# Four-layer transformer on one core: five stages' layer norms take their reciprocal root on VectorE instead of ScalarE, and two stages place the next batch's projections later

### What does this kernel compute?

```python
def _layernorm(x, axis=-1, eps=1e-05):
    m = jnp.mean(x, axis=axis, keepdims=True)
    v = jnp.var(x, axis=axis, keepdims=True)
    return (x - m) / jnp.sqrt(v + eps)

x = _layernorm(x + L0_attn(x))   # 16 heads, relative position bias
x = _layernorm(x + L0_ffn(x))    # one ternary 128 x 128 matrix
x = _layernorm(x + L1_attn(x))   # gated linear attention
x = _layernorm(x + L1_ffn(x))    # 16 experts, top two
x = _layernorm(x + L2_attn(x))   # causal, 16 heads
x = _layernorm(x + L2_ffn(x))    # rotary attention, an affine norm, 8 experts, an affine norm
x = _layernorm(x + L3_attn(x))   # 16 heads of 64, an affine norm
x = _layernorm(x + L3_ffn(x))    # 8 experts, entmax gates
```

### What does the change do?

A new class `RootedNorm` replaces `Norm` in layer 0's attention, the ternary part, causal attention, rotary attention, the block experts of layer 2 and wide attention; linear attention and the other two expert stages keep `Norm`. A step `root` computes the reciprocal root on VectorE: a start value from the bits of the variance, then three Newton steps, 11 dependent instructions on 128x8 elements. ScalarE takes no part in these norms. The `scale` of 8 tiles becomes two steps of 4 in the first four places (wide attention had that already; the block experts and the ternary part's last batch keep one). In layer 0 all 14 steps that project the next batch move between the maxima of unit 2, one to every second step; in rotary attention the 16 steps begin in the middle of unit 1, one to every third.

```diff
+ROOT_START, ROOT_STEPS = 0x5F3759DF, 3
+
+
+class RootedNorm(Norm):
+
+
+
+    PER_ROOT = 2 + 3 * ROOT_STEPS
+
+    def __init__(self, st):
+        super().__init__(st)
+        self.square = st.sbuf("square", [P, NT])
+        self.rooted = st.sem("norm_rooted")
+
+    def root_on_dve(self, v, c):
+        nc, rooted, var, root, square = self.nc, self.rooted, self.std, self.rstd, self.square
+        bits = mybir.dt.int32
+        v.wait_ge(*self.mv_done.at(NT * (c + 1)))
+        nc.vector.tensor_scalar(var[:, :], self.mv[:, :, 1], LN_EPS, None, ALU.add).then_inc(*rooted.up())
+        v.wait_ge(*rooted.now())
+        nc.vector.tensor_scalar(root[:, :].bitcast(bits), var[:, :].bitcast(bits), -0.5,
+                                float(ROOT_START), ALU.mult, ALU.add).then_inc(*rooted.up())
+        for _ in range(ROOT_STEPS):
+            v.wait_ge(*rooted.now())
+            nc.vector.tensor_tensor(square[:, :], root[:, :], root[:, :], ALU.mult).then_inc(*rooted.up())
+            v.wait_ge(*rooted.now())
+            nc.vector.scalar_tensor_tensor(square[:, :], square[:, :], -0.5, var[:, :], ALU.mult,
+                                           ALU.mult).then_inc(*rooted.up())
+            v.wait_ge(*rooted.now())
+            nc.vector.scalar_tensor_tensor(root[:, :], square[:, :], 1.5, root[:, :], ALU.add,
+                                           ALU.mult).then_inc(*rooted.up())
+
+    def scale_on_dve(self, v, c, src, dst, part=None):
+        if part != 1:
+            v.wait_ge(*self.rooted.at(self.PER_ROOT * (c + 1)))
+        for i in range(NT) if part is None else range(part * NT // 2, (part + 1) * NT // 2):
+            self.nc.vector.tensor_scalar(dst[:, i, :], src[:, i, :], self.mv[:, i, 0:1],
+                                         self.rstd[:, i:i + 1], ALU.subtract,
+                                         ALU.mult).then_inc(*self.out_done.up())
...
-    rows, norm = Rows(st, 2), Norm(st)
+    rows, norm = Rows(st, 2), RootedNorm(st)
     GROUPS = H // GROUP
 
     def maxima(u):
         b, g = units[u]
         steps = heads.max_plan(u)
         steps[0] = ([("fill", 0)] if u == 0 else []) + steps[0]
-        if g in (1, 2) and b + 1 < nb:
+        if g == 2 and b + 1 < nb:
             more = [("turn_in", HALF * (b + 1) + i) for i in range(HALF)] + proj.plan(b + 1)
-            for i, step in enumerate(more[7 * (g - 1):7 * g]):
-                steps[2 + 4 * i] = [step] + steps[2 + 4 * i]
+            for i, step in enumerate(more):
+                steps[2 + 2 * i] = [step] + steps[2 + 2 * i]
         if u + 1 < len(units):
             steps[8] = [("fill", u + 1)] + steps[8]
         if u + 1 < GROUPS:
@@ -964,8 +1005,8 @@
         if g < GROUPS - 1:
             return []
         return [[("turn_ctx", 2 * b)], [("turn_ctx", 2 * b + 1)], [("rows", 2 * b)], [("rows", 2 * b + 1)],
-                [("stats", b)], [], [("scale", b)], [], [], [], [("turn", 2 * b)], [("turn", 2 * b + 1)],
-                []] + (
+                [("stats", b)], [("root", b)], [("scale", b, 0)], [("scale", b, 1)], [],
+                [("turn", 2 * b)], [("turn", 2 * b + 1)], []] + (
...
-                elif kind == "stats":
-                    norm.on_act(a, args[0])
...
-        return [[("t_rows", 2 * b)], [("t_rows", 2 * b + 1)], [("t_stats", b)], [], [("t_scale", b)], [],
-                [], [("t_turn", 2 * b)], [("t_turn", 2 * b + 1)]]
+        return [[("t_rows", 2 * b)], [("t_rows", 2 * b + 1)], [("t_stats", b)], [("t_root", b)],
+                [("t_scale", b, 0)], [("t_scale", b, 1)], [], [("t_turn", 2 * b)], [("t_turn", 2 * b + 1)]]
...
-            ("t_stats", nb - 1), ("silu", 0, 0), ("q_sum", 0), ("silu_z", 0), ("t_scale", nb - 1)]
+            ("t_stats", nb - 1), ("silu", 0, 0), ("q_sum", 0), ("silu_z", 0),
+            ("t_root", nb - 1), ("t_scale", nb - 1)]
...
-                    late += [[("add", b - 1)], [], [("stats", b - 1)], [], [("scale", b - 1)], [],
-                             [("turn", HALF * (b - 1))], [("turn", HALF * (b - 1) + 1)]]
+                    late += [[("add", b - 1)], [], [("stats", b - 1)], [("root", b - 1)],
+                             [("scale", b - 1, 0)], [("scale", b - 1, 1)], [("turn", HALF * (b - 1))], [("turn", HALF * (b - 1) + 1)]]
...
-        if g in (1, 2) and b + 1 < nb:
-            for i, step in enumerate(proj.plan(b + 1)[8 * (g - 1):8 * g]):
-                steps[2 + 4 * i] = [step] + steps[2 + 4 * i]
+        if b + 1 < nb:
+            for i, step in enumerate(proj.plan(b + 1)):
+                n = 48 + 3 * i
+                if n // 32 == g:
+                    steps[n % 32] = [step] + steps[n % 32]
...
-                [("stats", b)], [], [("scale", b)], [], [("affine", b)], [], [],
+                [("stats", b)], [("root", b)], [("scale", b, 0)], [("scale", b, 1)], [("affine", b)], [], [],
...
-        late = [("stats_1", b), ("scale_1", b), ("affine", b, 0), ("affine", b, 1), ("affine", b, 2),
-                ("stats_2", b), ("scale_2", b)] + [
+        late = [("stats_1", b), ("root_1", b), ("scale_1", b), ("affine", b, 0), ("affine", b, 1),
+                ("affine", b, 2), ("stats_2", b), ("root_2", b), ("scale_2", b)] + [
...
-        later.extend([("stats_1", b), ("scale_1", b, 0), ("scale_1", b, 1), ("affine", b, 0),
-                      ("affine", b, 1), ("affine", b, 2), ("stats_2", b), ("scale_2", b, 0),
-                      ("scale_2", b, 1)])
+        later.extend([("stats_1", b), ("root_1", b), ("scale_1", b, 0), ("scale_1", b, 1),
+                      ("affine", b, 0), ("affine", b, 1), ("affine", b, 2), ("stats_2", b),
+                      ("root_2", b), ("scale_2", b, 0), ("scale_2", b, 1)])
```

More of the change, by code:

```diff
@@ L1107, in _ @@
                     norm.stats_on_dve(v, b, x[:, b * NT:(b + 1) * NT, :])
+                elif kind == "root":
+                    norm.root_on_dve(v, args[0])
                 elif kind == "scale":
-                    tiles = slice(args[0] * NT, (args[0] + 1) * NT)
-                    norm.scale_on_dve(v, args[0], x[:, tiles, :], x[:, tiles, :])
+                    b, part = args
+                    tiles = slice(b * NT, (b + 1) * NT)
+                    norm.scale_on_dve(v, b, x[:, tiles, :], x[:, tiles, :], part)
                 elif kind in tern.KINDS:
-                    tern.on_dve(v, kind, *args, bank)
+                    tern.on_dve(v, kind, args[0], args[1:], bank)
         @block.scalar
@@ L1136, in _ @@
                 elif kind in tern.KINDS:
-                    tern.on_act(a, kind, *args, bank)
+                    tern.on_act(a, kind, args[0], bank)
         @block.gpsimd
@@ L1157 @@
     W_READY = 7
-    KINDS = ("t_rows", "t_turn", "t_stats", "t_scale")
+    KINDS = ("t_rows", "t_turn", "t_stats", "t_root", "t_scale")
     def __init__(self, core):
@@ L1168, in __init__ @@
         self.loaded, self.stepped, self.summed = st.sem("loaded"), st.sem("stepped"), st.sem("summed")
-        self.rows, self.norm, self.turn = Rows(st, 2), Norm(st), Turn(st)
+        self.rows, self.norm, self.turn = Rows(st, 2), RootedNorm(st), Turn(st)
     def plan(self, b):
-        return [[("t_rows", 2 * b)], [("t_rows", 2 * b + 1)], [("t_stats", b)], [], [("t_scale", b)], [],
-                [], [("t_turn", 2 * b)], [("t_turn", 2 * b + 1)]]
+        return [[("t_rows", 2 * b)], [("t_rows", 2 * b + 1)], [("t_stats", b)], [("t_root", b)],
+                [("t_scale", b, 0)], [("t_scale", b, 1)], [], [("t_turn", 2 * b)], [("t_turn", 2 * b + 1)]]
     def released(self):
@@ L1227, in turn_on_pe, with on_dve @@
         self.turn.on_pe(self.tiles_of(c), bank)
-    def on_dve(self, v, kind, n, bank):
+    def on_dve(self, v, kind, n, part, bank):
         if kind == "t_rows":
@@ L1234, in on_dve @@
             self.norm.stats_on_dve(v, n, self.batch_of(n))
+        elif kind == "t_root":
+            self.norm.root_on_dve(v, n)
         elif kind == "t_scale":
-            self.norm.scale_on_dve(v, n, self.batch_of(n), self.batch_of(n))
+            self.norm.scale_on_dve(v, n, self.batch_of(n), self.batch_of(n), *part)
     def on_act(self, a, kind, n, bank):
-        if kind == "t_stats":
-            self.norm.on_act(a, n)
-        elif kind == "t_turn":
+        if kind == "t_turn":
             self.turn.on_act(a, n, self.core.x_chn[:, n * BANK:(n + 1) * BANK], bank)
@@ L2225, in causal_attention @@
     inverted, scaled, summed, x_added = (st.sem(n) for n in ("inverted", "scaled", "summed", "x_added"))
-    norm, turn = Norm(st), Turn(st)
+    norm, turn = RootedNorm(st), Turn(st)
     def maxima(u):
@@ L2267, in causal_attention @@
                 if g == 0 and half == 0 and j == 0 and b:
-                    late += [[("add", b - 1)], [], [("stats", b - 1)], [], [("scale", b - 1)], [],
-                             [("turn", HALF * (b - 1))], [("turn", HALF * (b - 1) + 1)]]
+                    late += [[("add", b - 1)], [], [("stats", b - 1)], [("root", b - 1)],
```

(28 more changed lines are left out.)

### What did one profiled run look like?

The page is one execution under the profiler, slowest core; times in us unless marked ns, Lnnn a source line. Parts: engine busy times, 40 slices in busy tenths (PEclk is TensorE's granted clock), DMA queues, the critical chain, the costliest instruction groups (busy, mean ns, idle before and its releaser), DMA issues. The chain is left out here.

```text
span 6133.7 us, 88302 instructions
## 1 busy us (share of the span) xinstructions
PE 5606.5 (91%) x33238; PEld 2856.0 (47%) x33238; DVE 3945.9 (64%) x6471; ACT 2828.8 (46%) x4476; POOL 1087.6 (18%) x731
## 2 busy tenths in 40 slices
PE   7989998688989999989999899979999989997999
PEld 2333333345557777742222376633333433334776
DVE  6777775785577777769888512257777777774412
ACT  4656566322233333347767633434444444443333
POOL 0010000120022222320210000014333334332000
PEclk7989999788989999989999899989999999998999
DMA  3111110001111111111111100000000000001000
GB/s 89 39 30 28 30 26 13 0 0 21 34 37 25 30 27 30 27 22 30 34 35 26 36 1 1 1 19 15 12 12 15 8 13 13 12 12 39 4 4 8
DMA packets 119146, 131.41 MB, mean 21 GB/s; under 512 B 44580, under 2 KB 67924, under 8 KB 118404
## 3 DMA queue, kind: packets, MB, share of 16 engines
q1 hardware_dynamic: 118216, 125.07, 9.5%
q10 hardware_dynamic: 504, 0.69, 0.1%
HBM read 102.29 MB, written 22.07 MB: 20 GB/s over the span
## 5 line engine op out<-in xcount | busy, mean ns | idle before, releaser
L542 DVE TENSOR_REDUCE l_max_parts<-l_p 128x2 f32<-128x1024 f32 x512 | 602.9, 1220 | 207.8 <-PE l_p L518 170.8
L688 ACT ACTIVATE attn_w<-l_p 128x512 f32<-128x512 f32 x1024 | 554.1, 596 | 378.6 <-PE l_p L678 270.1
L3386 DVE TENSOR_REDUCE wide_max_parts<-wide_p 128x2 f32<-128x1024 f32 x512 | 614.6, 1220 | 166.0 <-PE wide_p L3290 153.5
L2345 PE MATMUL caus_p<-caus_x_one,big 128*128 128x129 f32 x4608 | 639.1, 286 | 13.0 <-ACT big L2420 13.0
L542 DVE TENSOR_REDUCE rot_max_parts<-rot_p 128x2 f32<-128x1024 f32 x512 | 601.8, 1219 | 68.8 <-PE rot_p L518 66.6
L2420 ACT ACTIVATE big<-caus_p 128x512 f32<-128x512 f32 (+3 forms) x768 | 345.8, 489 | 592.5 <-PE caus_p L2331 436.3
L2345 PEld LDWEIGHTS caus_p<-caus_x_one,big 128*128 128x128 f32 x4608 | 589.2, 198 | 50.0 <-ACT big L2420 14.3
L2776 ACT ACTIVATE moe_hidden<-moe_experts,moe_b 128x512 f32<-128x512 f32 x512 | 349.6, 687 | 509.2 <-PE moe_experts L2764 508.8
L3309 PE MATMUL wide_p<-wide_q,wide_k 64*128 64x512 f32 x2048 | 525.6, 592 | 0.0
L3487 ACT ACTIVATE attn_w<-wide_p 128x1024 f32<-128x1024 f32 x342 | 349.7, 1024 | 352.9 <-PE wide_p L3309 351.5
L2786 PEld LDWEIGHTS moe_experts<-big,moe_hidden 128*128 128x128 f32 x4096 | 481.1, 194 | 51.3 <-issue 50.3
(11 more groups left out here) (516 smaller groups left out, 8372.8 us busy)
## 6 DMA issues: line engine op xcount, KB each, us to landing
pair_q_stack<-q_parts SPq DMA_DIRECT2D x576, 32.0 KB
pair_k_stack<-k_parts SPq DMA_DIRECT2D x576, 32.0 KB
wide_inverse<-inverse_rows SPq DMA_DIRECT2D x64, 256.0 KB
l_q_stack<-q_parts SPq DMA_DIRECT2D x279, 32.0 KB
l_k_stack<-k_parts SPq DMA_DIRECT2D x279, 32.0 KB
big<-in_L_ffn_W SPq DMA_DIRECT2D x32, 256.0 KB, 5.3
q_parts<-pair_parts_q SPq DMA_DIRECT2D x8, 768.0 KB, 3.6
k_parts<-pair_parts_k SPq DMA_DIRECT2D x8, 768.0 KB, 3.7
```

The costliest lines, as they stand in the source:

```text
L542: self.nc.vector.tensor_reduce(self.max_parts[:, 2 * p:2 * p + 2, n, half], pair[:, :, 0:self.width(n, half)], AX.X, ALU.max).then_inc(*se ...
L688: self.nc.scalar.activation(self.exps[t % len(self.exps)], bank, ACT.Exp).then_inc(*self.exped.up())
L2345: mm = nc.tensor.matmul(outs[o % 2][:, nq % 2 * (C + 1):(nq % 2 + 1) * (C + 1)], exps[h % 2][:, kb, nq * P:(nq + 1) * P], x_one[b % 2][:, ...
L3386: nc.vector.tensor_reduce(max_parts[:, :, n, h], side, AX.X, ALU.max).then_inc(*maxed.up())
```

### What were the times without the change?

| | before |
|---|---|
| time, median of 3 runs | 6142.39 us (6139.86 to 6145.15) |
| time of the profiled execution | 6135.48 us |
| its span | 6133.7 us |
| PE busy | 5606.5 us (91%) |
| DVE busy | 3945.9 us (64%) |
| ACT busy | 2828.8 us (46%) |
| POOL busy | 1087.6 us (18%) |

### Did it help?

Faster: a run takes 1.8% less time than it did.

The changed kernel takes 6034.84 us (6031.85 to 6037.21, 4 runs) beside 6143.1 us for the kernel before on the same chip: ratio 0.9824, interval 0.9807 to 0.9841, 108 us faster. The profiled execution has a span of 6035.4 us; the one before had 6133.7 us and was 7.6 us shorter than the median of its kernel, so that the two spans differ by 98.3 us and not by 108.

The account below looks back on a forecast made before the run. TensorE, busy 91% of the span, was taken to set the pace, stopped by ScalarE at norms. 77 + 25 + 9 - 19 = 92 us less gave 6050 us, put at 6045 for the clock; 8 in 10 between 5990 and 6090.

Parts of the forecast that it names:

- The direction: Whole kernel: faster by over 0.2% with chance 0.95, within 0.2% with 0.02, slower with 0.03.
- the main mechanism: At each norm inside a stage TensorE stands still because ScalarE does; removing this at 24 places saves 77 us.
- the table loads together with the wait: At each norm ScalarE loads the root's table, waits for VectorE's statistics, loads the exponential's table, then frees TensorE's banks.
- ScalarE's stops: TensorE's idle at 24 norms inside stages: 20 layer 0, 13 causal, 10 rotary, 18 block experts, 16 wide; 77 us.
- The price on VectorE: 11 dependent instructions, about 2.5 us per root; half charged at 15 places in layer 0, rotary, wide: 19 us; elsewhere hidden.
- 13 us there: Causal stage: three ScalarE stops of 4.34 us at norms, which the change should remove.
- The ends of stages: At the ends of stages the gain is nothing, since the root's chain on VectorE replaces the ScalarE chain.
- The halves and the projections: Scaling in halves and projections placed elsewhere shorten TensorE's waits for maxima: about 3 us at three places, 9 us.
- 25 us of clock: Half-clock stretches of TensorE behind the gaps, some 4.6 us each; 46 us could return at ten places, 25 counted.
- The rival that the prediction priced at about 6175 us: Around norms VectorE limits: 28 roots paid in full, 70 us; denser projections add 20 us; slower given chance 0.03.

### Why the total was met while several terms of the sum were not

The forecast was 6045 us, the kernel took 6034.8, beside 6143.1 before: 108 us less where 98 were expected. The direction and the main mechanism held. Several terms were off, and that the total came within 10 us is in part luck: two errors of some 24 us each, one each way, cancelled.

**The main cause.** Before the change ScalarE, which walks its steps in order, loaded the table of the square root, waited for VectorE's statistics (0.66 to 4.84 us at 21 of the 24 norms inside the stages), took the root and loaded the next table. TensorE, which needs ScalarE's results to free its banks, stood still for 2.6 to 4.4 us at each of the 24, 82.6 us in all: 3.4 us at a time in layer 0, 4.3 us in the causal stage, 3.1 us in the experts. With the root computed on VectorE in a step of its own, and scaling and projections as before, the kernel took 6068.0 beside 6138.5 us, 70 us less. In the changed kernel TensorE's idle time of the span is 64.6 us shorter and its busy time 33.7 us for the same matmuls, the second because the clock that it was granted was low for less of the time: in layer 0 the mean went from 0.96 to 0.99.

**What in ScalarE's stop was dear.** The prediction named the table loads together with the wait. With the root left on ScalarE, one step later in the plan, and everything else as in the changed kernel, the time was 6037.8 us, whose interval overlaps that of the changed kernel's 6034.8. The 36 loads for roots (1.28 us each, 46.2 us) were all made. With the root in the step of the statistics, all else the same, it was 6089.3 us. So it is the place of the step that costs: at one norm in layer 0 ScalarE waited 1.96 us on top of 2.9 us of loading and root, and TensorE idled 3.46 us; one step later ScalarE waited 0.01 us and TensorE 0.42 us. Newton's steps on VectorE are not needed for this gain. That the wait alone was the cost is not shown, since the later step also put the loads beside other work. At three norms of wide attention before the change ScalarE waited 0.01 to 0.22 us and TensorE still stood 2.6 to 2.8 us. With the later step TensorE stood 1.8 us at two norms of layer 0 and 2.2 to 2.5 us at three of wide attention without any wait of ScalarE. And in the experts, where the run with the root in the step of the statistics differs from the kernel before only by an empty step of the plan, three stops of 3.07 us went although ScalarE waited 4.83 us there as before.

The Trainium skill, in "ScalarE: Activation LUTs", section "What ACT_TABLE_LOAD costs", gives a load 1283 ns; the trace agrees (1283 ns in every one of the 36). It adds a drain of about 1380 ns for each switch of the set. The trace does not agree with that here: with the root one step later ScalarE's exponential ended at 329.30 us, the load began at 329.33 and took 1.28 us, the square root began at 330.62, 0.01 us after it, and the measurement decides.

**ScalarE's stops were sized well, in part by luck.** The prediction took one wait for each stage and counted 77 us. Rotary attention was given the 3.39 us of layer 0 and had 3.6 to 3.9, wide attention was given its shortest, 2.59 us, and had up to 3.9, so the 24 waits were 82.6 us. Summed over the traces, TensorE's idle time behind ScalarE fell from 123.4 to 38.5 us.

**The price on VectorE was too low.** The prediction charged 19 us, half of 2.5 us at 15 places, and none in the causal stage, in the experts or at the ends of stages. One root takes 2.1 us in the trace (11 instructions, 0.20 us apart), so the size of one was nearly right. But with the root alone moved, TensorE's idle time behind VectorE rose by 43.4 us, from 314.4 to 357.8. Part of that are waits for VectorE that ScalarE's stops had hidden: with the root on ScalarE all the time, but one step later, this idle time rose by 21.2 us, from 286.6 to 307.8, without any new work on VectorE. With the root on VectorE in that same step it was 330.7 us, 22.9 us more. Nine more instructions for each of the 32 roots, 1.8 us each, 58 us in all, made the kernel 64 us slower (6098.5 us). Layer 0, rotary and causal attention pay more for these than the added time (40.5 us for 12 norms inside the stages, 21.6 us added), and the clock of TensorE is lower too, 0.97 in layer 0 where it was 0.99. The experts and wide attention pay less than half (10.2 us for 15 roots, 27.0 us added), though wide attention differs by 6.5 us between traces of the same code.

**The causal stage gained nothing.** The prediction counted 13 us there. ScalarE's three stops of 4.34 us went, and three of 6.48 to 6.84 us in front of the transposes came, because root and scaling now run on VectorE one behind the other while the transposes keep their place in the plan. That this was not only the place of the transposes is shown by the run with them three steps later: 6034.3 us, no difference; TensorE then waited 3.94 us for VectorE to take the products away. With the root on ScalarE and scaling in halves the causal stage took 929.3 to 929.8 us, on VectorE 936.1, before the change 933.1.

**The ends of stages.** The prediction had no gain and no cost there. They cost: the transposes at the causal end waited 10.73 us where 9.09 us before, and over the seven roots at the ends of layer 0 and of the causal, rotary, expert and wide stages it is 11.5 us in all, since 2.1 us of instructions replace a root of 0.30 us and a reciprocal of 0.19, and the table load that is saved was one that ScalarE had made while it waited.

**The halves and the projections were worth 33 us, not 9.** With the root alone the kernel took 6068.0 us, with halves added 6056.9, with the projections moved as well 6034.8. The prediction looked at one wait of 4.96 us in layer 0 and counted 3 us at three places. Before the change there were six such waits of TensorE for maxima, 6.44, 4.96, 6.44 and 3.98 us in layer 0 and 4.03 us twice in rotary attention, 29.9 us; with the root alone they were 34.4 us, with the halves 17.6, and two of 3.54 us are left in the changed kernel. Scaling 4 tiles takes 1.10 us with GpSimd idle and 4.62 us beside its splitting, 8 tiles 8.42 us beside it. Since the intervals of the ratios are 0.15% to either side, 9 us, the division between halves and projections is rough; their sum is surer.

The Trainium skill, in "SBUF — State Buffer", section "SBUF: two separate sides", says that VectorE and GpSimd share a pair of ports, and that a GpSimd instruction, or a VectorE one in a 2-port mode or with two inputs in SBUF, holds it for its whole length while the other stands still. The slower scaling beside GpSimd agrees with that: one scaling of 0.34 us took 2.29 us and ended 0.08 us after a GpSimd subtraction of 2.12 us. In which mode the scaling ran no run shows.

**Together.** The root alone was forecast at 77 us of idle time and 25 us of clock less 19 us on VectorE, 83 us, and brought 70. In the traces that is 85.6 us less idle time behind ScalarE, 29.3 us less busy time and 43.4 us more idle time behind VectorE. Halves and projections were forecast at 9 and brought 33, or 38 if the 70 are taken from the 108. The forecast's terms made 92 us, rounded up to 98 for the clock, and the outcome was 108.

The rival that the prediction priced at about 6175 us, every root paid in full on VectorE and denser projections, was added up wrongly: its 70 and 20 us on the time before make about 6232 us. It did not come about, as the kernel was 108 us faster.

### What carries over to other kernels?

Before an operation is rewritten for another engine, look at what its engine does in order: if it waits there for another engine's result, move the step behind the result first, which here gave as much (6037.8 beside 6034.8 us) without new instructions. Then ask of each engine whether a further instruction beside the event is free; adding to the new work shows in one run what more of it costs, though not what the first part did. And look at which instructions run several times longer beside another engine's, and separate them in the order of the work.

### What was not expected of the hardware?

VectorE's scaling of a 128x128 tile with two columns as operands takes about 0.3 us, and 1.05 to 1.16 us on average (4.62 us for 4, 8.42 us for 8) while GpSimd copies and subtracts 128x1024 tiles. With ScalarE's stops gone, TensorE's same matmuls took 33.7 us less: a third of the gain came back through its clock. Whether each half-clock stretch follows an idle time was not tested one by one.
